# Exponentials in SBUF instead of in place in PSUM, in a gated cross-attention and mixture-of-experts kernel

## The chip, the core and the metric

The kernel runs on one core of a Trainium2 chip. The metric is the device time in microseconds. Five engines work side by side and meet through semaphores: TensorE (PE, with its weight loads PEld), VectorE (DVE), ScalarE (ACT), GpSimd (POOL) and SyncE (SP), which issues most of the transfers. "L1092" is line 1092 of the kernel before.

## What is computed

16 batch entries of 56 tokens attend to 1500 context rows each with 16 heads, then pass a mixture of 8 experts. What matters here is the attention:

```python
xn = _ln(x, ln1_s, ln1_b);  cn = _ln(context, lnc_s, lnc_b)
q = xn @ Wq;  k, v = jnp.split(cn @ Wkv, 2, axis=-1)          # 16 heads of 64
sim = jnp.einsum('bhid,bhjd->bhij', q * scale, k)             # with one null key in front
sim = jnp.where(mfull, sim, max_neg)
attn = jax.nn.softmax(sim, axis=-1)
out = jnp.einsum('bhij,bhjd->bhid', attn, v)
```

Everything is fp32 in the reference. The kernel makes each fp32 operand of a matmul into a high and a low fp16 half and adds three products.

## The kernel before

The key and value weights are folded into the queries and the output weights, so that a batch entry needs only its normalised context z (1500 rows of 128). The 1500 rows are 12 chunks of 125. For each batch entry b a **body** runs 12 **steps** c. All engines run the same bodies; an even and an odd body form one turn of a loop, and bodies at the start and the end are written out.

In step c of body b:

- TensorE (`body` of the tensor block) first computes the **scores** of the chunk two ahead (`sim`, L1410): six matmuls of 448 columns into one of two pairs of PSUM banks of S (pair c % 2). Then come the two halves of the **attention** of chunk c (`pv`, L1430, six matmuls into A), and between them, in steps 0 to 6, three **maxima** for the next batch entry (`aux`, L1469, one matmul each into one of the two banks of X). Before the maximum j it waits for the reduction j-2. Steps 7 to 11 have no maxima but some transposes and the next queries.
- ScalarE takes the exponential of the scores (`exps`, L811), 125 x 896 elements in place in PSUM, and then copies the result as fp16 into Ph (`exps_hi`, L816). Ph and Pl have four buffers.
- VectorE reduces the three maxima (L1158) and then makes the low half, Pl = S - Ph (`sub`, L1092).
- The scores of a chunk wait until the subtraction of two chunks earlier is done (`lo_done`), since it is the last reader of that bank pair.
- GpSimd normalises the context of a later batch entry: `split` (L528, L530, L536: high and low halves of z, first 8 chunks at the end of a body, the other 4 at the start of the next), `znorm` (small operations and L505), `centre` and `scale` (L516, L521: zf over 125 x 1536), `split_expert` in even bodies (L567 to L571), and `normalise` of the attention's output (L540, L542, L543). It cannot start `normalise` before the transfer of Rb has landed, and its order is fixed by the program.
- SyncE transposes the halves of z by DMA (`turn`, L407) into zTh and zTl. The first maximum of a body waits for zTh.

After every even body b >= 2 TensorE also projects the output of two batch entries (L1495 to L1497) ahead of the next body. After the last body the experts run.

The head of the kernel (the first 30 us) prepares the first batch entry on VectorE instead of GpSimd: L964, L1018 and L1027 are tensor_tensor operations of VectorE on SBUF, and L981 to L984 are small operations on the mask, first on 12 columns, later on 180. GpSimd meanwhile runs L600 and L606.

Of the kernel before, what the change touches and what calls it, by code (L numbers as in the profile page):

```python
# [5 lines left out]
def gated_cross_attention_moe_kernel(nc, x, ctx, mask, cols, rows, Wq, Wkv, Wo, wr, w1, b1, w2, b2,  # L6
# [3 lines left out]
    ALU = mybir.AluOpType  # L10
    ACT = mybir.ActivationFunctionType
    AX = mybir.AxisListType.X

    B, NQ, D = x.shape
# [7 lines left out]
    NC = 12  # L22
    CK = NKEY // NC
    R = H * NQ
    HR = R // 2
# [15 lines left out]
    PB = 4  # L41
# [15 lines left out]
    with es:  # L57
        def sb(name, shape, dt=fp32):
            return es.enter_context(nc.sbuf_tensor(name, shape, dt))

        def sem(name):
            return es.enter_context(nc.semaphore(name))
# [10 lines left out]
        ql = sb("ql", [D, 2, R], fp16)  # L73
        PP = sb("PP", [128, 2, PB, R], fp16)
        Ph, Pl = PP[0:CK, 0], PP[0:CK, 1]
        mask_s = sb("mask_s", [CK, B, NC], mybir.dt.uint8)
        maskf = sb("maskf", [CK, B, NC])
        mbias = sb("mbias", [CK, B, NC])
        mcol = sb("mcol", [CK, B, NC], fp16)
        mb = sb("mb", [CK, 2, NC])  # L80
# [106 lines left out]
        S = es.enter_context(nc.psum_tensor("S", [128, 4, 512], fp32))  # L187
# [51 lines left out]
        hi_done = sem("hi_done")  # L239
        e_done = sem("e_done")  # L240
        lo_done = sem("lo_done")
        pv_done = sem("pv_done")
# [518 lines left out]
        def _(act):  # L761
# [38 lines left out]
            def scores_of(c):  # L800
                return S[0:CK, 2 * (c % 2):2 * (c % 2) + 2, 0:HR]

            def exps(b, c, p):

                s = scores_of(c)
                act.wait_ge(sim_done, NC * b + c + 1)
                if not (isinstance(b, int) and NC * b + c < PB):
                    act.wait_ge(pv_done, NC * b + c + 1 - PB)
                if c == 0:
                    act.wait_ge(mb_done, b + 1)  # L810
                act.activation(s, s, ACT.Exp, bias=mb[:, p, c:c + 1]).then_inc(e_done, 1)  # L811

            def exps_hi(b, c):

                act.wait_ge(e_done, NC * b + c + 1)
                act.activation(Ph[:, c % PB, :].rearrange("p (a r) -> p a r", a=2), scores_of(c),  # L816
                               ACT.Copy).then_inc(hi_done, 1)

            def value_copy(k):

# [28 lines left out]
            def body(b, p, f):  # L849
                nb, np_ = b + 1, 1 - p  # L850

                for c in range(NC):
# [5 lines left out]
                    if exp_slot:  # L858
                        exps(*ahead(b, c), p if c + 2 < NC else np_)
                    if c == NC - 1 and f["main"] and f["prep"]:  # L860
                        a_copy(b, f["tail"])
                    if exp_slot:
                        exps_hi(*ahead(b, c))
# [82 lines left out]
        def _(dve):  # L946
# [141 lines left out]
            def sub(b, c):  # L1088

                k = c % PB  # L1090
                dve.wait_ge(hi_done, NC * b + c + 1)
                dve.tensor_tensor(Pl[:, k, :].rearrange("p (a r) -> p a r", a=2),  # L1092
                                  S[0:CK, 2 * (c % 2):2 * (c % 2) + 2, 0:HR],
                                  Ph[:, k, :].rearrange("p (a r) -> p a r", a=2), ALU.subtract).then_inc(lo_done, 1)

            def reciprocals(b):

# [67 lines left out]
            def body(b, p, f):  # L1165
                nb, np_ = b + 1, 1 - p
                for c in range(NC):
# [32 lines left out]
                    if (f["main"] and c + 2 < NC) or (f["prep"] and c + 2 >= NC):  # L1200
                        sub(*ahead(b, c))
# [121 lines left out]
        def _(pe):  # L1323
# [70 lines left out]
            def turned(n, p):  # L1394

                return 16 * ((n - p) // 2 + 1) if isinstance(n, int) else (n - p) * 8 + 16

            def sim(b, c, p):

                if c == 0:  # L1400
                    pe.wait_ge(slot_done, b + 1)
                    pe.wait_ge(qlo_done, 2 * b + 2)
                    for half in range(2):
                        pe.wait_ge(zth_in[p][half], turned(b, p))
                        pe.wait_ge(ztl_in[p][half], turned(b, p))
                if not (isinstance(b, int) and NC * b + c < 2):
                    pe.wait_ge(lo_done, NC * b + c - 1)
                for n, (z, q) in enumerate(((zTh, qh), (zTh, ql), (zTl, qh))):
                    for a in range(2):
                        ins = mm(S[:, 2 * (c % 2) + a, 0:HR], z[:, p, c, :], q[:, p, a * HR:(a + 1) * HR],  # L1410
                                 start=(n == 0), stop=(n == 2))
                ins.then_inc(sim_done, 1)
# [87 lines left out]
            def body(b, p, f):  # L1500
                for c in range(NC):
                    scores = f["main"] if c + 2 < NC else f["prep"]
                    if scores:
                        sim(*ahead(b, c), p if c + 2 < NC else 1 - p)
                    for part in range(3):
                        if f["prep"]:
                            aux(b, p, c, part, f)
                        if f["main"] and part < 2:
                            pv(b, c, p, f["tail"], part)
                    if f["tokens"] and c == 11:  # L1510
                        pe.wait_ge(y_done, B - 2)
                        transpose_tokens(1, 0, GT, X[:, 1])
                        transpose_tokens(2, GT, ND, X[:, 0])
                    if f["dispatch"] and c == 0:
                        route(4, 0, ND)
                    if f["dispatch"] and c == 9:
                        choose()
                    if f["dispatch"] and c == 1:
                        ranks()
                    if f["tokens"] and c == 8:  # L1520
                        pe.wait_ge(slot_done, b + 2)
                        project(b, 0)
                    if c == NC - 1 and f["y"] and not f["tokens"]:
                        pe.wait_ge(null_done, 2 * b + 6)
                        project(b, 0)
# [33 lines left out]
            def up(u, at):  # L1559

                if u < 4:
                    pe.wait_ge(lo_done, NC * B)
                else:
                    pe.wait_ge(gl_done, u - 3)
                if u < NU:
                    xh, xl = (xsT[:, i, u * TT:(u + 1) * TT] for i in range(2))
                else:
                    xh, xl = (v[:, ND * TT:NTOK] for v in (xTh, xTl))
                for f in range(FC):
                    o = S[:, u % 4, f * TT:(f + 1) * TT]  # L1570
                    ws = bass.ds(at + f * 128, 128)
                    mm(o, wh_v[:, ws], xh, start=True, stop=False)
                    mm(o, wh_v[:, ws], xl, start=False, stop=False)
                    ins = mm(o, wl_v[:, ws], xh, start=False, stop=True)
                ins.then_inc(h_ready, 1)
# [52 lines left out]
            pe.wait_ge(xs_in[0], 16)  # L1628
            pe.wait_ge(wsplit, 2 * E)
            up(0, at[0])  # L1630
            up(1, at[1])
            for u in range(NU):
                if u + 2 == NU // 2:
                    pe.wait_ge(xs_in[1], 16)
                if u + 2 < NU:
                    up(u + 2, at[u + 2])
                down(u, at[u])
                if u == U_Y:
                    project(B, 1)
                if u == U_TOK:  # L1640
                    pe.wait_ge(y_done, B)
                    transpose_tokens(3, ND, NT, X[:, 1])
# [49 lines left out]
```

## Time and profile before

| | |
|---|---|
| three runs | 678.02, 674.95 and 673.54 us, median 674.95 |
| the profiled execution's span | 671.9 us, first to last instruction |
| TensorE matmul busy | 633.7 us, 94% |
| VectorE busy | 542.7 us, 81% |
| ScalarE busy | 443.9 us, 66% |
| GpSimd busy | 421.2 us, 63% |
| granted TensorE clock, mean | 0.974 |

Of the profiled execution the page gives the span; its time with what lies around it is one of the three in the first row, which stand 1.6 to 6.1 us above that span. Matmul rows overlap one another, so that a busy TensorE is not one at its peak. Spans of GpSimd are rough.

### The profile page before, as it was taken

How to read it: one execution, taken by the hardware profiler on the slowest of the kernel's cores; microseconds unless marked ns; L12 is line 12 of the kernel's file. 1: busy time of each engine (PE TensorE's matmuls, PEld its weight loads, DVE VectorE, ACT ScalarE, POOL GpSimd, SP SyncE). 2: the span in 40 equal slices, each digit the busy share in tenths (PEclk: the TensorE clock that was granted, in tenths of full speed). 3: DMA queues.
4: the chain of work that ended last, by engine and by line, in shares of the span. 5: the costliest groups of instructions: out<-in, count | busy, mean ns of one | idle time of the engine just before them, and what ended most of it. 6: DMA issues, size and time to landing. Idle time of an engine off the chain costs nothing.

```text
span 671.9 us, 13955 instructions
## 1 busy us (share of the span) xinstructions
PE 633.7 (94%) x4558; PEld 368.7 (55%) x4558; DVE 542.7 (81%) x961; ACT 443.9 (66%) x537; POOL 421.2 (63%) x492
## 2 busy tenths in 40 slices
PE   3788999999999999999999999999999999999985
PEld 3635555556554565556555655565556554564785
DVE  5875979797889879897989798979797878866464
ACT  2405686868577766867677768676868577668653
POOL 7478635788657863686368636865659696537213
PEclk9758999999999999999999999999999999999998
DMA  9336125351719060818082613633270612003112
GB/s 249 52 102 57 38 39 59 74 93 33 90 29 140 28 93 28 128 40 93 28 100 68 72 49 78 90 45 49 59 109 28 142 28 47 29 2 83 47 50 53
DMA packets 82441, 45.62 MB, mean 68 GB/s; under 512 B 65395, under 2 KB 75699, under 8 KB 82411
## 3 DMA queue, kind: packets, MB, share of 16 engines
q1 hardware_dynamic: 81400, 44.32, 38.1%
q0 software_dynamic: 448, 0.80, 0.4%
q8 instruction: 18, 0.29, 0.2%
q10 hardware_dynamic: 562, 0.10, 0.1%
q14 instruction: 13, 0.10, 0.1%
HBM read 29.19 MB, written 2.52 MB: 47 GB/s over the span
## 4 chain that ended last, share of the span: by engine, by line
PE 57%; POOL 15%; DMA 8%; DVE 7%; issue 6%; ACT 3%; SPq 2%; POOLq 1%; DVEq 0%; ACTq 0%
PE S L1410 21%; PE A L1430 20%; PE X L1469 9%; DVE PP L1092 2%; DMA Rb<-r_scratch 2%; POOL An L540 2%; DMA S<-Af 2%; POOL z_lo L536 2%; DMA zTh<-z_hi 2%; PE A L1354 1%; POOL zf L521 1%; DMA raw<-ctx_dram 1%; POOL zf L516 1%; POOL Anl L543 1%; POOL z_hi L530 1%
## 5 line engine op out<-in xcount | busy, mean ns | idle before, releaser
L811 ACT ACTIVATE S<-S,mb 125x896 f32<-125x896 f32 x192 | 187.7, 978 | 158.2 <-PE S L1410 156.1
L1092 DVE TENSOR_TENSOR PP<-S,PP 125x896 f16<-125x896 f32 x192 | 208.3, 1085 | 56.2 <-ACT PP L816 56.0
L1158 DVE TENSOR_REDUCE mx<-X 128x1 f32<-128x500 f32 x336 | 215.6, 671 | 24.9 <-PE X L1469 18.9
L1430 PE MATMUL A<-PP,z_hi 125*128 125x448 f16 x768 | 207.8, 352 | 0.1
L816 ACT ACTIVATE PP<-S 125x896 f16<-125x896 f32 x192 | 175.7, 915 | 5.6
L1469 PE MATMUL X<-zTh,qh 128*128 128x500 f16 x336 | 130.7, 394 | 10.2 <-DVE mx L1158 6.6
L1430 PE MATMUL A<-PP,z_lo 125*128 125x448 f16 x384 | 123.6, 352 | 0.0
L1430 PEld LDWEIGHTS A<-PP,z_hi 125*128 125x128 f16 x768 | 75.0, 98 | 70.2 <-DVE PP L1092 0.6
L1410 PE MATMUL S<-qh,zTh 128*128 128x448 f16 x384 | 104.1, 352 | 2.5 <-DVE PP L1092 2.5
L1410 PE MATMUL S<-qh,zTl 128*128 128x448 f16 x384 | 104.0, 352 | 0.0
L1410 PE MATMUL S<-ql,zTh 128*128 128x448 f16 x384 | 103.9, 352 | 0.0
L540 POOL TENSOR_TENSOR An<-Af,Rb 128x896 f32<-128x896 f32 x16 | 33.4, 2085 | 75.7 <-DMA Rb<-r_scratch 75.7
L1469 PEld LDWEIGHTS X<-zTh,qh 128*128 128x128 f16 x336 | 44.1, 132 | 49.6 <-DVE mx L1158 14.5
L1410 PEld LDWEIGHTS S<-qh,zTl 128*128 128x128 f16 x384 | 37.5, 98 | 35.1
L1410 PEld LDWEIGHTS S<-ql,zTh 128*128 128x128 f16 x384 | 37.2, 97 | 35.5
L1430 PEld LDWEIGHTS A<-PP,z_lo 125*128 125x128 f16 x384 | 37.1, 97 | 32.5
L1410 PEld LDWEIGHTS S<-qh,zTh 128*128 128x128 f16 x384 | 34.7, 98 | 33.8 <-DVE PP L1092 12.4
L536 POOL TENSOR_TENSOR z_lo<-zf,z_hi 125x508 f16<-125x508 f32 (+1 forms) x31 | 50.1, 1618 | 4.6 <-POOL z_hi L530 3.7
L521 POOL TENSOR_TENSOR zf<-zf,rs 125x1536 f32<-125x1536 f32 x15 | 41.3, 2754 | 2.2 <-POOL zf L516 1.8
L516 POOL TENSOR_TENSOR zf<-raw,mu 125x1536 f32<-125x1536 f32 x15 | 41.3, 2753 | 0.2
L505 POOL TENSOR_TENSOR rs<-tmp,mhalf 125x12 f32<-125x12 f32 x15 | 34.1, 2275 | 2.2 <-POOL tmp L504 1.8
L1151 DVE BATCH_NORM_STATS2 st<-raw 125x6 f32<-125x128 f32 x168 | 34.9, 277 | 0.0
(258 smaller groups left out, 895.2 us busy)
## 6 DMA issues: line engine op xcount, KB each, us to landing
raw<-ctx_dram SPq DMA_DIRECT2D x14, 750.0 KB
Rb<-r_scratch SPq DMA_DIRECT2D x16, 448.0 KB, 3.6
wst<-in_w_dram SPq DMA_DIRECT2D x16, 256.0 KB
w<-in_w_dram SPq DMA_DIRECT2D x8, 256.0 KB
raw<-ctx_dram SPq DMA_DIRECT2D x2, 672.0 KB
early<-in_Wkv_dram SPq DMA_DIRECT2D x2, 512.0 KB, 9.3
xs_scratch<-Wo_s SPq DMA_DIRECT2D x1, 784.0 KB, 5.8
ys_scratch<-raw SPq DMA_DIRECT2D x3, 224.0 KB, 2.5
```

Of the source, the lines that this page charges most:

```text
L516: ins = pool.tensor_tensor(zf[:, :, :], raw[:, p], wide(mu[:, :]), ALU.subtract)
L521: ch.link(pool.tensor_tensor(zf[:, :, :], zf[:, :, :], wide(rs[:, :]), ALU.mult))
L536: pool.tensor_tensor(lo, z, hi, ALU.subtract).then_inc(done, 1)
L540: ch.link(pool.tensor_tensor(An[:, :, :], Af[:, :].rearrange("d (h n) -> d h n", n=NQ), Rb[:, :].rearrange("d (h n) -> d h n", n=NQ), ALU. ...
L811: act.activation(s, s, ACT.Exp, bias=mb[:, p, c:c + 1]).then_inc(e_done, 1)
L816: act.activation(Ph[:, c % PB, :].rearrange("p (a r) -> p a r", a=2), scores_of(c), ACT.Copy).then_inc(hi_done, 1)
L1092: dve.tensor_tensor(Pl[:, k, :].rearrange("p (a r) -> p a r", a=2), S[0:CK, 2 * (c % 2):2 * (c % 2) + 2, 0:HR], Ph[:, k, :].rearrange("p ( ...
L1151: ins = dve.bn_stats(st[:, k, :], raw[:, p, k, :])
L1158: dve.reduce_max(mx4[:, np_].rearrange("q k t -> q (k t)")[:, j:j + 1], X[:, j % 2, 0:KB], AX).then_inc(mx_red, 1)
L1410: ins = mm(S[:, 2 * (c % 2) + a, 0:HR], z[:, p, c, :], q[:, p, a * HR:(a + 1) * HR], start=(n == 0), stop=(n == 2))
L1430: ins = mm(A[:, a, 0:HR], z[:, p, c, :], q[:, k, a * HR:(a + 1) * HR], start=(c == 0 and n < 2), stop=(c == NC - 1 and n >= 4))
L1469: mm(X[:, j % 2, 0:KB].rearrange("p (c k) -> p c k", k=CK), qh[:, np_, t:R:RT], zTh[:, np_, blk * KC:(blk + 1) * KC, 0:CK], start=True, st ...
```

## The change

The exponential no longer writes over the scores in PSUM but into a new SBUF tensor Pf with two buffers of 896 fp32 columns. The fp16 copy and the subtraction read Pf. The waits follow: the exponential waits for the subtraction of two chunks earlier (the last reader of its Pf buffer), the copy takes over the wait for a free Ph buffer, and the scores wait for the exponential of two chunks earlier instead of its subtraction. The first expert units wait for the last exponential likewise. No engine gets an instruction more or less, or in another order.

```diff
+        Pf = sb("Pf", [CK, 2, R])
...
             def exps(b, c, p):
 
-                s = scores_of(c)
                 act.wait_ge(sim_done, NC * b + c + 1)
+                if not (isinstance(b, int) and NC * b + c < 2):
+                    act.wait_ge(lo_done, NC * b + c - 1)
+                if c == 0:
+                    act.wait_ge(mb_done, b + 1)
+                act.activation(Pf[:, c % 2, :].rearrange("p (a r) -> p a r", a=2), scores_of(c), ACT.Exp,
+                               bias=mb[:, p, c:c + 1]).then_inc(e_done, 1)
+
+            def exps_hi(b, c):
+
+                act.wait_ge(e_done, NC * b + c + 1)
                 if not (isinstance(b, int) and NC * b + c < PB):
                     act.wait_ge(pv_done, NC * b + c + 1 - PB)
-                if c == 0:
-                    act.wait_ge(mb_done, b + 1)
-                act.activation(s, s, ACT.Exp, bias=mb[:, p, c:c + 1]).then_inc(e_done, 1)
-
-            def exps_hi(b, c):
-
-                act.wait_ge(e_done, NC * b + c + 1)
-                act.activation(Ph[:, c % PB, :].rearrange("p (a r) -> p a r", a=2), scores_of(c),
-                               ACT.Copy).then_inc(hi_done, 1)
+                act.activation(Ph[:, c % PB, :], Pf[:, c % 2, :], ACT.Copy).then_inc(hi_done, 1)
...
                 dve.wait_ge(hi_done, NC * b + c + 1)
-                dve.tensor_tensor(Pl[:, k, :].rearrange("p (a r) -> p a r", a=2),
-                                  S[0:CK, 2 * (c % 2):2 * (c % 2) + 2, 0:HR],
-                                  Ph[:, k, :].rearrange("p (a r) -> p a r", a=2), ALU.subtract).then_inc(lo_done, 1)
+                dve.tensor_tensor(Pl[:, k, :], Pf[:, c % 2, :], Ph[:, k, :], ALU.subtract).then_inc(lo_done, 1)
...
                 if not (isinstance(b, int) and NC * b + c < 2):
-                    pe.wait_ge(lo_done, NC * b + c - 1)
+                    pe.wait_ge(e_done, NC * b + c - 1)
...
                 if u < 4:
-                    pe.wait_ge(lo_done, NC * B)
+                    pe.wait_ge(e_done, NC * B)
```

## Rows read from the trace of the kernel before

**Rows 1.** The page, chain of work that ended last, by engine and line.
```profile
PE S L1410 21%; PE A L1430 20%; PE X L1469 9%; DVE PP L1092 2%; DMA Rb<-r_scratch 2%; POOL An L540 2%; DMA S<-Af 2%; POOL z_lo L536 2%; DMA zTh<-z_hi 2%; PE A L1354 1%; POOL zf L521 1%; DMA raw<-ctx_dram 1%; POOL zf L516 1%; POOL Anl L543 1%; POOL z_hi L530 1%
```
**Rows 2.** Chain in order of time: start us, us, what; one step and the next.
```profile
245.86 1.14 PE S L1410 x6
...
248.56 0.22 PE X L1469
248.78 1.13 PE S L1410 x6
```
**Rows 3.** Timeline of one step (start us, us, engine), and all subtractions by line.
```profile
246.50 1.08 DVE L1092 TENSOR_TENSOR PP<-S,PP 125x896 f16<-125x896 f32 x1
247.49 2.00 DVE L1158 TENSOR_REDUCE mx<-X 128x1 f32<-128x500 f32 x3
249.41 1.08 DVE L1092 TENSOR_TENSOR PP<-S,PP 125x896 f16<-125x896 f32 x1
...
247.04 0.98 ACT L811 ACTIVATE S<-S,mb 125x896 f32<-125x896 f32 x1 [0.99 <-PE S L1410]
...
L1092 DVE TENSOR_TENSOR PP<-S,PP x192: 1071/1081/1093, 60.0 to 622.6; 125x896 f16<-125x896 f32 x192
```
**Rows 4.** Waits of TensorE's scores for VectorE: total us, times, longest us.
```profile
PEld S L1410 <- DVE PP L1092: 12.4, 36, 1.2
...
PE S L1410 <- DVE PP L1092: 2.5, 9, 0.8
```
**Rows 5.** Timeline of the kernel's head, VectorE, then GpSimd.
```profile
14.10 1.23 DVE L964 TENSOR_TENSOR xn<-x_s,mu 112x1024 f32<-112x1024 f32 x1
...
19.10 0.89 DVE L983 TENSOR_SCALAR mbias<-mbias 125x12 f32<-125x12 f32 x1
...
20.43 1.75 DVE L1018 TENSOR_TENSOR zf<-zf,rs 125x1536 f32<-125x1536 f32 x1
...
26.15 1.21 DVE L1027 TENSOR_TENSOR z_lo<-zf,z_hi 125x1016 f16<-125x1016 f32 x1
...
34.24 0.25 DVE L983 TENSOR_SCALAR mbias<-mbias 125x180 f32<-125x180 f32 x1
...
13.83 2.29 POOL L600 TENSOR_TENSOR rs<-tmp,mhalf 125x12 f32<-125x12 f32 x1 [2.15 <-DVE tmp L1007]
...
18.92 1.04 POOL L606 TENSOR_TENSOR xTl<-xT,xTh 128x448 f16<-128x448 f32 x1
...
20.58 2.49 POOL L606 TENSOR_TENSOR xTl<-xT,xTh 128x448 f16<-128x448 f32 x1
```
**Rows 6.** Timeline of two bodies: the long operations of GpSimd, one subtraction.
```profile
246.29 2.75 POOL L516 TENSOR_TENSOR zf<-raw,mu 125x1536 f32<-125x1536 f32 x1
249.22 2.75 POOL L521 TENSOR_TENSOR zf<-zf,rs 125x1536 f32<-125x1536 f32 x1 [0.18 <-POOL zf L516]
...
282.67 2.75 POOL L516 TENSOR_TENSOR zf<-raw,mu 125x1536 f32<-125x1536 f32 x1
...
283.56 1.08 DVE L1092 TENSOR_TENSOR PP<-S,PP 125x896 f16<-125x896 f32 x1
```
**Rows 7.** Turn of a body: timeline rows, transposes to landing (us), first maximum in the chain.
```profile
261.48 1.08 DVE L1092 TENSOR_TENSOR PP<-S,PP 125x896 f16<-125x896 f32 x1
...
261.83 2.08 POOL L540 TENSOR_TENSOR An<-Af,Rb 128x896 f32<-128x896 f32 x1 [9.86 <-DMA Rb<-r_scratch]
...
268.88 2.12 POOL L536 TENSOR_TENSOR z_lo<-zf,z_hi 125x1016 f16<-125x1016 f32 x1 [0.18 <-POOL z_hi L530]
...
303.55 2.12 POOL L536 TENSOR_TENSOR z_lo<-zf,z_hi 125x1016 f16<-125x1016 f32 x1 [0.18 <-POOL z_hi L530]
...
zTh<-z_hi SPq DMA_TRANSPOSE x32, 3.4
...
274.69 0.38 PE L1469 MATMUL X<-zTh,qh 128*128 128x500 f16 x1
...
311.61 0.21 PE X L1469
```
**Rows 8.** The activation of t7, by line: ns min/median/max, first and last start.
```profile
L895 ACT ACTIVATE P<-t,shift x16: 290/292/293, 72.4 to 606.1; 128x7 f32<-128x7 f32 x16
```

## Prediction

> **What bounds the kernel now.** I read the chain of waits first, as a share of the span by engine and line, and then the same chain in order of time. The chain is mostly TensorE: scores (L1410), attention (L1430) and maxima (L1469) make up half of it and the subtraction L1092 stands at 2% [rows 1]. In order of time one step of the first seven of a batch entry is a closed row of TensorE pieces: 1.14 us of scores, then three maxima of some 0.22 us with two halves of attention between them, and the next step starts 2.92 us after the last (245.86 to 248.78) with nothing in between [rows 2]. So in these steps TensorE has no idle time to give away.
>
> Next I read VectorE in the same stretch on the timeline. Its step is one subtraction of 1.08 us and three reductions in 2.00 us. They overlap at their ends, and each row starts where the one before it is ending [rows 3]. VectorE is therefore as full as TensorE: its next subtraction comes 2.91 us after the last. TensorE needs those reductions, because X has two banks and maximum j waits for reduction j-2. Whatever holds VectorE in these seven steps holds TensorE soon after. In the last five steps there are no maxima and VectorE has holes, so there a late subtraction is covered by the two steps that its chunk runs ahead.
>
> ScalarE stands idle 0.99 us before the exponential of such a step, waiting for the scores [rows 3]. GpSimd is off the chain in the steps, but its work is long single operations.
>
> **The change, part by part.** No instruction is added, removed or put elsewhere; 192 exponentials, 192 copies and 192 subtractions get other operands and waits.
>
> *The wait of the scores moves from the subtraction to the exponential.* This frees the bank pair two operations earlier. What it can give is what TensorE waits for the subtraction today: 2.5 us of matmul idle in total, 12.4 us if all the idle time of the weight loads is counted [rows 4]. These are the bounds, and they overlap, because a weight load waits while the matmul before it still runs. I take 5 us, nearer the matmul's own row.
>
> *The exponential and the copy.* The exponential now waits for the subtraction of two chunks earlier, which in the steps of [rows 2, 3] has finished nearly a step before; a delay there of up to a step is covered. The exponential writes SBUF instead of PSUM and the copy reads SBUF. The only activation of the loop that reads a data tile from SBUF, seven elements of t7, takes 292 ns in all [rows 8]. If all of that came on top of the copy, ScalarE would lose 0.29 us in a step, under an idle time of 0.99 us [rows 3]; from below it is nothing. I cost it at nothing. If the cover were gone, in the last five steps, 5 x 0.29 x 16 = 23 us would be the extreme.
>
> *The subtraction's own duration.* Today it reads one PSUM and one SBUF operand, 896 elements in 1.08 us. The nearest row with both in SBUF is L1027, also fp16 from fp32 minus fp16: 1016 elements in 1.21 us at a time when GpSimd ran nothing [rows 5]. Scaled, 896/1016 x 1.21 = 1.07 us. So by itself it costs the same.
>
> *The subtraction beside GpSimd.* This is the part that decides. At the head of the kernel the two engines work on SBUF at once, and the rows show what happens. GpSimd's L606 takes 1.04 us at 18.92 and 2.49 us at 20.58, for the same shape. The second lies under VectorE's L1018, a tensor_tensor with both inputs in SBUF, from 20.43 to 22.18; it ends 0.89 us behind it, as if it had begun when L1018 was done [rows 5]. The other way round, VectorE's L983 on 12 elements takes 0.89 us at 19.10 and ends with the L606 of 18.92 to 19.96, where 180 elements take 0.25 us later [rows 5]. So each of the two can be made to wait for the end of the other's instruction. Today no subtraction of the loop is in that position, since one input is in PSUM: its 192 rows lie between 1071 and 1093 ns whatever GpSimd does [rows 3]. After the change all 192 have both inputs in SBUF.
>
> What these rows leave open is whether a two-input subtraction is itself held, since L983 has one tensor input. The Trainium skill (SBUF — State Buffer, section "Who interferes with whom") says that a VectorE instruction with two SBUF inputs contends with a GpSimd instruction that reads SBUF, and that whichever comes second waits for the whole of the first. By that rule both prices below are paid and the sum is the 734 us; if only GpSimd were held, as the two L606 rows show by themselves, it would be the 696 us of the first rival. On the side of GpSimd the trace agrees with that rule (2.49 against 1.04 us).
>
> Now the price, from two bodies of the steady state. In each of these bodies GpSimd runs L516 and L521 over 1536 elements, 2.75 us each [rows 6].
> - Odd body: L516 runs 246.29 to 249.04 and the subtraction wants to start at 246.50. It waits 2.54 us. L521 is then held until the subtraction ends, at about 250.1, and runs to 252.85. VectorE does its three reductions (about 1.9 us) and comes with the next subtraction at 252.0: 0.9 us more. From the 3.4 us TensorE is spared 0.4, since the first reduction of the row at 247.49 [rows 3] ends at about 248.16 and the maximum that waits for it starts at 248.56 [rows 2]. Cost 3.0 us.
> - Even body: L516 starts at 282.67, 0.89 us before a subtraction (283.56): 1.86 + 0.9 - 0.4 = 2.4 us.
>
> Then the turn. In the last five steps GpSimd goes from L540 at 261.83 through five wide operations to L536, which ends at 271.00; SyncE then issues the transpose of zTh, which lands 3.4 us after its issue in the median, at about 274.5, and the first maximum of the next body starts at 274.69 [rows 7]. There are 0.2 us to spare. Four subtractions fall into this chain, each 1.08 us. The first, at 261.48, holds L540 by 0.7 us; the others either hold the next operation by up to a whole subtraction or are themselves held. Following the order through, L536 ends 3.4 us later, or 4.7 us where a close race at L543 goes to VectorE. That makes the first maximum of the next body late by 3.2 to 4.5 us; I take 3.2. After an even body the projection lies before the next maximum: L536 ends at 305.67, the transpose would land at about 309.2, and the first maximum starts at 311.61 [rows 7]. That covers 2.4 of some 2.9 us and leaves 0.5 us.
>
> Sum per pair of bodies: 3.0 + 2.4 + 3.2 + 0.5 = 9.1 us. 14 bodies (b = 0 to 13) have L516 and L521 beside subtractions, that is 7 pairs: 64 us. Less the gain of 5: 59 us. The profiled span of 671.9 becomes 731, and with the 3 us by which the median of the runs (674.95) stands above the span, 734 us.
>
> Bounds of this part. From below nothing, if the engines pass each other. From above: laying the timelines of both engines over each other, 101 of the 192 subtractions of 60.0 to 622.6 us [rows 3] start inside a GpSimd operation over 0.3 us long, and their waits to its end sum to 109 us. If all of that reached TensorE, 784 us.
>
> **The rivals.**
> - *Only one side is held.* If GpSimd wins its races, the turn costs nothing and the steps 7 x 5.4 - 5 = 33 us: 708 us. For it: GpSimd starts its next operation 0.18 us after the last [rows 7], so it is often first. If VectorE is never held, the steps cost nothing and the turn 7 x 3.7 - 5 = 21 us: 696 us. Against the first stand the 0.2 us of cover, against the second L983.
> - *The engines pass each other.* Then only the scores' earlier release counts and the kernel is faster: 675 - 5 = 670 us, 663 at best. For it: at 14.10 L964, with two SBUF inputs, runs through GpSimd's L600 (13.83 to 16.12) in a plain 1.23 us [rows 5]. Against: L600 reads 12 elements and spends its time computing; L606, which streams 448, was held. It decides where a held subtraction costs under the 0.4 us of room.
> - *Everything counts.* Each wait of the 109 us reaches TensorE, 784 us; against it, the holes of VectorE in the last five steps.
> - *ScalarE becomes the bound* in the last five steps: half of the 23 us, 682 us.
>
> **How the numbers follow.** Chances: my forecast 0.58, one side only 0.22, pass each other 0.10, everything 0.08, ScalarE 0.02. The time is that of the forecast, 734 us. Low end: the cheaper one-sided case, 696. High end: the turn at its dear branch (1.3 us longer) after all 14 bodies, 18 us, and no gain from the scores, 5 us: 757. Outside lie the passing case, the full ceiling and a little more, 0.2 in all. About 1% is what a measurement of this kernel tells from no change: 668 to 682. The passing case lies half below that and half in it, 0.05 and 0.05; ScalarE adds 0.01 to the same and 0.01 to slower; the rest is slower, 0.89.
>
> **What would show it.** In the profile after: L1092's successor no longer at 1.08 us but spread from 1.08 to over 3, mean near 1.6; L521 and the wide GpSimd rows longer or later; TensorE waiting on VectorE's reductions in the first steps beside L516, and on zTh at the heads of even bodies; waits of scores on the subtraction gone. Wrong would be shown by 192 subtractions at an even 1.08 us, or by long ones with a TensorE that doesn't wait.

## The result and the profile after

| | before | after |
|---|---|---|
| median of the runs | 674.25 us (671.03 to 678.02, 4 runs) | 740.72 us (737.88 to 741.19, 4 runs) |
| span of the profiled execution | 671.9 us | 735.4 us |
| VectorE busy | 542.7 us | 616.0 us |
| GpSimd busy | 421.2 us | 519.6 us |
| ScalarE busy | 443.9 us | 455.9 us |
| granted TensorE clock, mean | 0.974 | 0.966 |

The changed kernel is slower: ratio 1.0986, 95% interval 1.0956 to 1.1015. The lines have moved: the subtraction L1092 is now L1094, the copy L816 is L819, and GpSimd's L516, L521, L536, L540 are L517, L522, L537, L541.

The chain of work that ended last, on the page of the kernel after, by engine and then by line, beside [rows 1]:

```profile
PE 31%; POOL 26%; DVE 14%; issue 12%; DMA 11%; ACT 3%; SPq 2%; POOLq 1%; DVEq 0%; ACTq 0%
PE A L1430 10%; PE S L1410 10%; PE X L1469 6%; DVE mx L1158 5%; DVE PP L1094 5%; POOL An L541 4%; DMA Rb<-r_scratch 3%; POOL z_lo L537 3%; DMA zTh<-z_hi 3%; POOL Anh L543 2%; DMA S<-Af 2%; POOL Anl L544 1%; POOL z_hi L531 1%; POOL xs_scratch L699 1%; DMA r_scratch<-R 1%
```

TensorE's scores, attention and maxima were half of the chain and are a quarter; VectorE and GpSimd have 40% between them. The costliest groups of the same page (line, engine, operation, shape, count | busy us, mean ns of one | idle us before them and what ended it):

```profile
L811 ACT ACTIVATE Pf<-S,mb 125x896 f32<-125x896 f32 x192 | 192.7, 1004 | 204.6 <-PE S L1410 198.8
L1094 DVE TENSOR_TENSOR PP<-Pf,PP 125x896 f16<-125x896 f32 x192 | 285.9, 1489 | 33.7 <-ACT PP L819 33.3
...
L819 ACT ACTIVATE PP<-Pf 125x896 f16<-125x896 f32 x192 | 182.2, 949 | 7.1
L1469 PE MATMUL X<-zTh,qh 128*128 128x500 f16 x336 | 134.2, 404 | 57.4 <-DVE mx L1158 29.4
...
L522 POOL TENSOR_TENSOR zf<-zf,rs 125x1536 f32<-125x1536 f32 x15 | 49.7, 3316 | 2.2 <-POOL zf L517 1.8
```

Before, the subtraction and the maxima read:

```profile
L1092 DVE TENSOR_TENSOR PP<-S,PP 125x896 f16<-125x896 f32 x192 | 208.3, 1085 | 56.2 <-ACT PP L816 56.0
...
L1469 PE MATMUL X<-zTh,qh 128*128 128x500 f16 x336 | 130.7, 394 | 10.2 <-DVE mx L1158 6.6
```

No instruction was added, yet 192 subtractions are busy for 77.6 us more (285.9 - 208.3). All their durations after, in ns, least, median and most, beside the last row of [rows 3]:

```profile
L1094 DVE TENSOR_TENSOR PP<-Pf,PP x192: 1073/1101/3529, 57.2 to 684.1; 125x896 f16<-125x896 f32 x192
```

```profile
PE X L1469 <- DVE mx L1158: 29.4, 38, 3.3
PE X L1469 <- DMA zTh<-z_hi: 26.1, 9, 5.9
```

Before, these were 6.6 and 2.7 us. The wait of the scores for the subtraction [rows 4] is gone from the list.

One meeting in an odd body, where [rows 3, 6] show before: the timeline after, first VectorE, then GpSimd (start us, us):

```profile
268.19 2.56 DVE L1094 TENSOR_TENSOR PP<-Pf,PP 125x896 f16<-125x896 f32 x1
270.67 1.86 DVE L1158 TENSOR_REDUCE mx<-X 128x1 f32<-128x500 f32 x3
272.45 1.85 DVE L1094 TENSOR_TENSOR PP<-Pf,PP 125x896 f16<-125x896 f32 x1
...
267.05 2.75 POOL L517 TENSOR_TENSOR zf<-raw,mu 125x1536 f32<-125x1536 f32 x1
269.98 3.38 POOL L522 TENSOR_TENSOR zf<-zf,rs 125x1536 f32<-125x1536 f32 x1 [0.18 <-POOL zf L517]
```

The subtraction of 268.19 lies under L517, which ends at 269.80; it ends 0.95 us after that, much as if it had begun there, 1.5 us late. L522 in turn takes 0.63 us more than 2.75, and ends at 273.36; the next subtraction, of 272.45, ends 0.94 us later. L522 held it for 0.77 us. The chain in order of time of the same stretch says that this reaches TensorE and, at its end, the turn:

```profile
268.19 0.81 DVE PP L1094
...
272.45 0.81 DVE PP L1094
...
277.00 0.21 DVE R L1099
...
278.84 3.55 DMA Rb<-r_scratch
...
282.66 2.62 POOL An L541
...
294.51 3.21 DMA zTh<-z_hi
...
297.97 0.40 PE X L1469
```

Before, this part of a body was TensorE's alone [rows 2]. Now the late subtractions make the reciprocal L1099 late, that the transfer of Rb, that GpSimd's normalisation, that zTh, and that the first maximum of the next body.

The length of each body shows where the time came from. The table is worked out from the starts of the copy of A into Af (L1143) at the end of every body; body i lies between the copies of i-1 and i.

```
body         1    2    3    4    5    6    7    8    9   10   11   12   13   14   15
before    34.6 34.2 36.9 34.6 36.3 34.1 36.3 34.2 36.3 34.1 36.3 34.2 38.2 39.3 27.6
after     36.8 42.0 44.2 38.3 38.3 39.2 38.4 38.3 38.3 40.6 38.3 39.7 43.3 46.9 29.4
more       2.2  7.8  7.3  3.7  2.0  5.1  2.1  4.1  2.0  6.5  2.0  5.5  5.1  7.6  1.8
```

The differences sum to 64.8 us, the span's to 63.5: nearly all of the loss is in the bodies, less 1.4 us by which the first copy comes earlier.

TensorE's idle time before the maxima grew by 47.2 us (57.4 - 10.2), which is less than the loss. TensorE is also busy for 16.4 us more (650.1 - 633.7), and part of that goes with its granted clock. Before, it is 1.00 (2.4 GHz) in each of the 15 bodies. After, it falls to 0.50 (1.2 GHz) for some us in six of them: to 0.96 in the mean of bodies 2, 3, 6, 10 and 12, and to 0.93 in body 14. Each time TensorE had just waited, or was still waiting, 2.06 to 5.9 us for zTh; but after the waits of 2.42, 2.43 and 2.00 us in bodies 4, 8 and 13 the clock stayed at 1.00. Rows: body 6 before; then after, body 6, body 8 and 2 us of body 6 behind its wait (start:end, length, busy time and count of PE, PEld, DVE, ACT and POOL, granted clock, DMA share, GB/s):

```profile
273.68:307.83 34.15, 33.95 (x224) 18.30 (x223) 30.37 (x52) 25.23 (x30) 26.19 (x28) 1.00 0.52 80
...
295.29:334.50 39.21, 36.04 (x234) 18.96 (x233) 35.21 (x53) 25.95 (x30) 33.67 (x29) 0.96 0.50 72
372.85:411.11 38.26, 34.58 (x234) 18.49 (x233) 35.14 (x53) 25.96 (x30) 32.89 (x29) 1.00 0.46 74
300.00:302.00 2.00, 2.00 (x7) 0.85 (x6) 2.00 (x4) 0.00 (x0) 1.26 (x5) 0.50 0.87 297
```

An estimate of the price, from the lengths of these six bodies times the missing part of the clock in each: at most 11.5 of the 64.8 us. That the waits made the clock fall is read from their order in time and was not tried by a run.

### The profile page after: what moved, and what is told of

It reads as the page before. It is cut to its first block, busy times and chain, and to the rows that moved or that the text cites. A ratio compares the mean times of both kernels' runs of the same rounds, so it can differ in the third digit from the quotient of the medians.

```text
span 735.4 us, 14145 instructions
## 1 busy us (share of the span) xinstructions
PE 650.1 (88%) x4558; PEld 371.0 (50%) x4558; DVE 616.0 (84%) x961; ACT 455.9 (62%) x537; POOL 519.6 (71%) x492
## 4 chain that ended last, share of the span: by engine, by line
PE 31%; POOL 26%; DVE 14%; issue 12%; DMA 11%; ACT 3%; SPq 2%; POOLq 1%; DVEq 0%; ACTq 0%
PE A L1430 10%; PE S L1410 10%; PE X L1469 6%; DVE mx L1158 5%; DVE PP L1094 5%; POOL An L541 4%; DMA Rb<-r_scratch 3%; POOL z_lo L537 3%; DMA zTh<-z_hi 3%; POOL Anh L543 2%; DMA S<-Af 2%; POOL Anl L544 1%; POOL z_hi L531 1%; POOL xs_scratch L699 1%; DMA r_scratch<-R 1%
## 5 line engine op out<-in xcount | busy, mean ns | idle before, releaser
L811 ACT ACTIVATE Pf<-S,mb 125x896 f32<-125x896 f32 x192 | 192.7, 1004 | 204.6 <-PE S L1410 198.8
L1094 DVE TENSOR_TENSOR PP<-Pf,PP 125x896 f16<-125x896 f32 x192 | 285.9, 1489 | 33.7 <-ACT PP L819 33.3
L1430 PE MATMUL A<-PP,z_hi 125*128 125x448 f16 x768 | 211.8, 358 | 1.1 <-DVE PP L1094 1.1
L819 ACT ACTIVATE PP<-Pf 125x896 f16<-125x896 f32 x192 | 182.2, 949 | 7.1
L1469 PE MATMUL X<-zTh,qh 128*128 128x500 f16 x336 | 134.2, 404 | 57.4 <-DVE mx L1158 29.4
L1430 PE MATMUL A<-PP,z_lo 125*128 125x448 f16 x384 | 125.9, 358 | 0.0
L541 POOL TENSOR_TENSOR An<-Af,Rb 128x896 f32<-128x896 f32 x16 | 40.1, 2507 | 78.2 <-DMA Rb<-r_scratch 78.2
L537 POOL TENSOR_TENSOR z_lo<-zf,z_hi 125x508 f16<-125x508 f32 (+1 forms) x31 | 62.9, 2030 | 4.6 <-POOL z_hi L531 3.7
L522 POOL TENSOR_TENSOR zf<-zf,rs 125x1536 f32<-125x1536 f32 x15 | 49.7, 3316 | 2.2 <-POOL zf L517 1.8
L1410 PEld LDWEIGHTS S<-qh,zTh 128*128 128x128 f16 x384 | 36.7, 99 | 26.8 <-issue 2.6
L517 POOL TENSOR_TENSOR zf<-raw,mu 125x1536 f32<-125x1536 f32 x15 | 43.0, 2867 | 0.2
L506 POOL TENSOR_TENSOR rs<-tmp,mhalf 125x12 f32<-125x12 f32 x15 | 36.0, 2400 | 2.2 <-POOL tmp L505 1.8
```

Source lines behind the costliest of these rows:

```text
L506: ins = pool.tensor_tensor(r, t1, mhalf[0:m.shape[0], 0:n], ALU.pow)
L517: ins = pool.tensor_tensor(zf[:, :, :], raw[:, p], wide(mu[:, :]), ALU.subtract)
L522: ch.link(pool.tensor_tensor(zf[:, :, :], zf[:, :, :], wide(rs[:, :]), ALU.mult))
L537: pool.tensor_tensor(lo, z, hi, ALU.subtract).then_inc(done, 1)
L541: ch.link(pool.tensor_tensor(An[:, :, :], Af[:, :].rearrange("d (h n) -> d h n", n=NQ), Rb[:, :].rearrange("d (h n) -> d h n", n=NQ), ALU. ...
L811: act.activation(Pf[:, c % 2, :].rearrange("p (a r) -> p a r", a=2), scores_of(c), ACT.Exp, bias=mb[:, p, c:c + 1]).then_inc(e_done, 1)
```

## The experiments

The first four ran beside the kernel before at 675.02 us, the last two beside it at 674.62 us.

**One SBUF input instead of two.** The kernel after, with a VectorE instruction in the subtraction's place that reads Pf alone:

```diff
-                dve.tensor_tensor(Pl[:, k, :], Pf[:, c % 2, :], Ph[:, k, :], ALU.subtract).then_inc(lo_done, 1)
+                dve.tensor_reduce(Pl[:, k, :], Pf[:, c % 2, :].unsqueeze(2), AX, ALU.max).then_inc(lo_done, 1)
```

> The changed kernel, with the subtraction replaced by a VectorE reduction over a last axis of length one, which has the same 896 outputs and about the same duration but reads Pf alone: one SBUF input. Pl is then a rounded copy of Pf, so the low half is left out. Exponential, copy, waits and the early release of the scores are those of the change. Theory (two SBUF inputs and GpSimd hold each other): the loss goes and the early release remains, 665 to 675 us. Rival (the SBUF operands of ScalarE or the moved waits cost the time): stays near 740 us. The time against 674 us is also the price of the release, which I put at 5 us.

Measured: 674.14 us, ratio 0.9991 (0.9964 to 1.0018). By line, in the trace of this kernel:

```profile
L1094 DVE TENSOR_REDUCE PP<-Pf x192: 1067/1078/1089, 58.8 to 622.5; 125x896 f16<-125x896 f32 x192
```

```profile
L1469 PE MATMUL X<-zTh,qh 128*128 128x500 f16 x336 | 130.8, 395 | 14.3 <-DVE mx L1158 9.4 <-DMA zTh<-z_hi 3.1 <-DVE ql L1120 1.8
...
L1410 PE MATMUL S<-qh,zTh 128*128 128x448 f16 x384 | 104.0, 352 | 0.0
```

The spread is gone and so is the whole loss, although Pf, the moved waits and ScalarE's dearer operations (exponential 1003 ns, copy 949 ns, as after) are all still there. So ScalarE's cost is hidden. And the early release gives nothing: the 2.5 us for which matmuls of the scores waited are now 0.0, but the maxima wait 14.3 us in place of 10.2, 4.1 us more, so that the time that TensorE saved at the scores seems to be spent before the maxima.

**Two SBUF inputs alone.** The other way round, the kernel before, where the exponential stays in PSUM with all waits as they were, and only the subtraction's place gets two SBUF inputs (Pf is here a tensor that is filled once):

```diff
+        Pf = sb("Pf", [CK, 2, R])
...
+            ch.link(dve.memset(Pf[:, :, :], 0.0))
...
-                dve.tensor_tensor(Pl[:, k, :].rearrange("p (a r) -> p a r", a=2),
-                                  S[0:CK, 2 * (c % 2):2 * (c % 2) + 2, 0:HR],
-                                  Ph[:, k, :].rearrange("p (a r) -> p a r", a=2), ALU.subtract).then_inc(lo_done, 1)
+                dve.tensor_tensor(Pl[:, k, :], Pf[:, c % 2, :], Ph[:, k, :], ALU.mult).then_inc(lo_done, 1)
```

> The kernel before, with exponential, copy and all waits as they were; only the subtraction is replaced by a product of Ph with a tile of zeros in SBUF, so that it has two SBUF inputs. The low half is zero, which leaves it out. Theory: the whole loss comes back by this alone, 735 to 750 us, a little over the changed kernel since the scores still wait for the slower operation. Rival (ScalarE or the waits): stays near 674 us.

Measured: 741.5 us, ratio 1.0969 (1.0915 to 1.1023), the loss of the whole change. The durations spread as after:

```profile
L1094 DVE TENSOR_TENSOR PP<-Pf,PP x192: 1069/1110/3051, 59.2 to 689.9; 125x896 f16<-125x896 f32 x192
```

Together the two runs settle the cause: two SBUF inputs in one VectorE instruction, and nothing else of the change. This run lacks the early release, and in its trace the scores wait 8.1 us for the subtraction; yet it takes the time of the kernel after, which again gives the release no value that its interval (3.6 us either way) could tell.

**The steps freed, and the turn freed.** Two kernels that take the second SBUF input away in one place only, to split the loss as the prediction did. In the first, the steps in which zf is made:

```diff
+                if 2 <= c <= 8:
+                    dve.tensor_reduce(Pl[:, k, :], Pf[:, c % 2, :].unsqueeze(2), AX, ALU.max).then_inc(lo_done, 1)
+                else:
                     dve.tensor_tensor(Pl[:, k, :], Pf[:, c % 2, :], Ph[:, k, :], ALU.subtract).then_inc(lo_done, 1)
```

> The changed kernel with the one-input reduction of e1 in steps 0 to 6 only (chunks 2 to 8, low half left out there); steps 7 to 11 keep the subtraction with two SBUF inputs. What is left of the loss is that of the turn. Theory by the terms of the prediction: 674 - 5 + 26 = 695 us. Rival (only the steps are held): near 670 us; rival (the turn is all): near 740 us.

In the second, with `if not 2 <= c <= 8`, the other steps, in which most of the turn's GpSimd work lies:

> The mirror image of e3: the one-input reduction in steps 7 to 11 (chunks 9, 10, 11, 0 and 1, low half left out there), the subtraction with two SBUF inputs in steps 0 to 6. What is left is the loss of the steps. Theory by the terms of the prediction: 674 - 5 + 38 = 707 us. The losses of e3 and e4 against e1 should add up to that of the changed kernel within 10 us, if the two places are independent.

Measured: 702.36 us with the steps freed, ratio 1.039 (1.0339 to 1.0441), that is 27 us over before; 722.04 us with the turn freed, ratio 1.0678 (1.0624 to 1.0731), 47 us. The waits of the first, from the trace of its longest run (707.5 us):

```profile
PE X L1472 <- DMA zTh<-z_hi: 19.6, 9, 4.7
...
PE X L1472 <- DVE mx L1161: 9.0, 13, 3.0
```

and of the second:

```profile
PE X L1472 <- DVE mx L1161: 39.7, 40, 3.4
...
PE X L1472 <- DMA zTh<-z_hi: 7.1, 7, 3.0
```

Each place makes its own kind of wait, as predicted: the turn zTh, the steps the reductions. But 27 and 47 are 74 us, some 8 more than both places cost together; with the other place present, the steps add 38.4 us (740.7 - 702.4) and the turn 18.7 (740.7 - 722.0). They overlap, and the chain of the kernel with the turn freed shows how:

```profile
350.75 0.81 DVE PP L1097
...
351.75 0.21 DVE R L1102
...
357.40 2.62 POOL An L541
...
367.19 3.29 DMA zTh<-z_hi
```

zTh is late here although most of the turn's subtractions hold nothing: the steps started the turn late, by way of the reciprocal L1102. (The subtraction of chunk 8, made in step 6, is still beside L541, which takes 2.62 us instead of 2.08 [rows 7].) A late step can therefore be paid for again at the turn; with the turn freed, zTh is waited for 7.1 us against 2.7 before, which is over half of the 8. That the rest of the overlap has this cause too is not shown.

**zf in quarters.** If a subtraction waits for the rest of one GpSimd instruction, shorter ones should cost it less. The kernel after, with both operations on zf cut into four:

```diff
-                ins = pool.tensor_tensor(zf[:, :, :], raw[:, p], wide(mu[:, :]), ALU.subtract)
+                for k in range(0, NC, 3):
+                    ins = pool.tensor_tensor(zf[:, k:k + 3, :], raw[:, p, k:k + 3],
+                                             mu[:, k:k + 3].unsqueeze(2).broadcast_to([CK, 3, D]), ALU.subtract)
```

(and the scaling alike).

> The changed kernel, with each of GpSimd's two operations on zf (125 x 1536) cut into four of 125 x 384; the computation is whole. Theory (a subtraction waits for the end of the one GpSimd instruction that it meets): a wait beside zf is at most some 0.7 us instead of up to 2.75, so the longest subtractions beside zf shrink from about 3.5 us to under 1.9, and some 1.5 us of each of 14 bodies come back: 715 to 725 us. Rival (what counts is GpSimd's total work, whatever its pieces): 740 us or a little more for the added starts.

Measured: 749.01 us, ratio 1.1079 (1.1036 to 1.1122), slower than the uncut kernel. Timeline of one body:

```profile
351.08 4.03 POOL L518 TENSOR_TENSOR zf<-raw,mu 125x384 f32<-125x384 f32 x4
...
352.22 1.42 DVE L1099 TENSOR_TENSOR PP<-Pf,PP 125x896 f16<-125x896 f32 x1
...
355.29 4.03 POOL L525 TENSOR_TENSOR zf<-zf,rs 125x384 f32<-125x384 f32 x4 [0.18 <-POOL zf L518]
...
355.35 1.72 DVE L1099 TENSOR_TENSOR PP<-Pf,PP 125x896 f16<-125x896 f32 x1
...
358.77 1.50 DVE L1099 TENSOR_TENSOR PP<-Pf,PP 125x896 f16<-125x896 f32 x1
```

and the waits of this kernel:

```profile
PE X L1474 <- DMA zTh<-z_hi: 32.0, 12, 5.9
PE X L1474 <- DVE mx L1163: 15.0, 26, 3.0
```

The subtraction's wait did shrink, to at most 1.72 - 1.08 = 0.64 us here, and the maxima wait 15.0 us for reductions instead of 29.4. But now a subtraction gets in between the pieces: four of them take 4.03 us, where one whole operation took 2.75 or 3.38. (Four that meet no subtraction take 3.18 us, at 43.46, so that 0.43 us of it are the added starts.) zTh comes later, 32.0 us of waits instead of 26.1, and the projection L1500 waits 7.7 us for GpSimd's Anl instead of 2.1. Together that takes back 11.5 of the 14.4 us: GpSimd pays most of what VectorE saves. The expectation that only VectorE's side matters, 715 to 725 us, failed, and the rival, by which GpSimd's whole time counts, held, though 749 is more than its "little more" than 740. Why the kernel is even 8 us slower than the uncut one is not shown. Of the 12.1 us between the two spans, 5.3 lie ahead of the first copy of A into Af, and TensorE is busy for 7.1 us more (657.2 - 650.1) at a granted clock of 0.952 instead of 0.966; the one run at 0.97 took 743.91 us.

**zf only written.** The two operations on zf become fills of 1.38 us each, which read nothing:

```diff
-                ins = pool.tensor_tensor(zf[:, :, :], raw[:, p], wide(mu[:, :]), ALU.subtract)
+                ins = pool.memset(zf[:, :, :], 0.0)
...
-                ch.link(pool.tensor_tensor(zf[:, :, :], zf[:, :, :], wide(rs[:, :]), ALU.mult))
+                ch.link(pool.memset(zf[:, :, :], 0.0))
```

> The changed kernel, with GpSimd's two operations on zf replaced by one memset of zf each (half as long, and they write SBUF without reading it); the normalised context is left out, so z is zero. Subtractions keep two SBUF inputs. Theory (only GpSimd instructions that read SBUF are in the way): subtractions beside these memsets last 1.08 us and the loss of the odd bodies' steps is gone; the weight split and the turn remain: 695 to 715 us. Rival (any GpSimd instruction is in the way): subtractions beside the memsets stretch up to 2.4 us, 715 to 730 us.

Measured: 720.26 us, ratio 1.0657 (1.0625 to 1.069). The timeline of one meeting:

```profile
339.94 1.38 POOL L517 MEMSET zf<- 125x1536 f32 x1
...
341.09 1.08 DVE L1094 TENSOR_TENSOR PP<-Pf,PP 125x896 f16<-125x896 f32 x1
...
341.47 1.38 POOL L522 MEMSET zf<- 125x1536 f32 x1 [0.15 <-POOL zf L517]
```

The subtraction starts inside the first fill and the second starts inside the subtraction, and all three keep their plain durations. So it is with each of the 13 subtractions of this trace that start inside such a fill: all take 1.08 us. What holds a two-input subtraction is thus GpSimd's reading of SBUF, not its being busy. That agrees with the Trainium skill (SBUF — State Buffer, section "Who interferes with whom"), which exempts a GpSimd instruction that only writes. The time came out above the range expected and within that of the rival, which the rows rule out. These two operations are worth only 740.7 - 720.3 = 20 us, a little over half of what the steps add (38.4); and the fills are also 2.7 us shorter per body, so that 20 is rather too much for the holding alone. The rest of the steps' loss would then come from GpSimd's other reading work in them; that is argued, and no run took it apart.

## Why the prediction was right or wrong

- **The subtraction's own duration, and ScalarE: right.** 1073 ns at the least against the 1.07 us scaled from [rows 5]. The copy went from 915 to 949 ns and the exponential from 978 to 1004, within the bound, and without effect.
- **Less the gain of 5 us from the scores' early release: wrong.** The run with one SBUF input gives 0 (by its interval between 2.4 us faster and 1.2 slower than before). The step that failed was to take idle time of one wait as time that the kernel would gain. In the seven full steps VectorE is as full as TensorE, as the prediction itself had read, so that scores which start earlier only meet the reductions earlier. Since the other misses below cancel, it is what is left of the miss on the span: 59 us forecast, 63.5 measured.
- **Odd steps, 3.0 us: too dear.** They cost about 1.9: 1.48 us held by L517 and 0.77 by L522, less the 0.4 spared. The prediction laid the new waits over the timeline of before, where L516 starts 0.21 us ahead of the subtraction [rows 3, 6]. After, L517 comes behind that subtraction and starts 1.14 us ahead of the next, since GpSimd itself had been held on the way (L537 at 258.08 takes 2.08 us for a shape that took 1.15). A hold moves the phase of the next meeting.
- **The turn after an odd body, 3.2 us: too dear; after an even body, 0.5 us: nothing to see in the steady bodies.** In five bodies the first maximum waits 2.42 to 2.44 us for zTh, as at 297.97:

```profile
297.97 0.40 PE L1469 MATMUL X<-zTh,qh 128*128 128x500 f16 x1 [2.43 <-DMA zTh<-z_hi]
```

- **Even steps, 2.4 us: too dear where the clock stayed up.** The even bodies 4 and 8, at a granted clock of 1.00, are 3.7 and 4.1 us longer; less the 2.4 of the turn, 1.3 to 1.7 us are left. The even bodies 6, 10 and 12, at 0.96, are 5.1 to 6.5 us longer.
- **The granted clock: a term that the prediction did not have.** It took TensorE's speed as given. The lower clock in six bodies costs up to the 11.5 us estimated above.
- **Sum per pair, 9.1 us, taken seven times: right in total only.** In the steady bodies 5 to 12 a pair costs 7.3 us, with three of the four even bodies at the lower clock; at full clock it is about 6 (2.0 and 3.7 to 4.1). Bodies 2 and 3 cost 15.1 and bodies 13 to 15 together 14.5. There GpSimd has more to do (gates and expert weights early, the experts' rows late), and its reading work is now held by the subtractions that it meets; the clock fell in bodies 2, 3 and 14. In the chain of body 2 one GpSimd operation follows another:

```profile
154.05 3.38 POOL zf L522
...
157.76 1.74 POOL wst L568
...
166.98 2.95 POOL An L541
...
179.08 3.25 DMA zTh<-z_hi
```

and the first maximum of body 3 waits 4.0 us for zTh, that of body 14 5.9 us. The prediction priced two steady bodies and multiplied; the bodies at both ends, where GpSimd has no gap to be late in, were not priced. The lower steady price on one side, the dearer ends and the clock on the other cancel by luck: 64 us were summed, 63.4 are in the table with the earlier first copy (64.8 - 1.4). That the head and tail bodies are dearer for this reason is read from the trace and was not tried by a run.
- **Steps and turn added up as independent: wrong.** Alone they cost 47 and 27 us, not 38 and 26, and together 66.
- **The ceiling of 784 us: counted too low.** The timelines of before give 126 subtractions that start inside a GpSimd operation over 0.3 us long, and 133 us of waits, not 101 and 109. The forecast does not rest on it.

## What to carry to other kernels

Before an operand is moved from PSUM to SBUF, count the SBUF inputs of every VectorE instruction that reads it: with two, it and a GpSimd instruction that streams from SBUF can hold each other, and here 192 such subtractions beside GpSimd's work cost 10%, while the same move under a one-input instruction cost nothing. Where GpSimd's result has a due time, cutting its operations shorter moved most of the wait from VectorE to GpSimd; what took the wait away in these runs was a second operand in PSUM, as before, a single SBUF input, or a GpSimd operation that reads nothing. A wait that goes away is worth something only if the engine that it held has nothing else to wait for right after. And waits of TensorE can cost more than their length, where its granted clock falls after them, as in six bodies here.

## What the runs showed that was not expected

Small GpSimd operations are held like long ones. The seven elements of t, before and after, by line:

```profile
L558 POOL TENSOR_TENSOR t<-mneg,mx x16: 203/212/215, 59.4 to 582.5; 128x7 f32<-128x7 f16 x16
```

```profile
L559 POOL TENSOR_TENSOR t<-mneg,mx x16: 208/1058/1063, 56.7 to 641.6; 128x7 f32<-128x7 f16 x16
```

The median is five times what it was, and it lies in the turn's chain. The ceiling of the prediction had counted only GpSimd operations over 0.3 us; on GpSimd's side the short ones count too.

A long GpSimd operation need not hold a subtraction. L506 raises 12 elements per partition to a power; it reads and writes SBUF and takes 2.27 us, and the subtraction that starts inside it keeps its plain time:

```profile
264.08 2.27 POOL L506 TENSOR_TENSOR rs<-tmp,mhalf 125x12 f32<-125x12 f32 x1 [0.18 <-POOL tmp L505]
265.27 1.08 DVE L1094 TENSOR_TENSOR PP<-Pf,PP 125x896 f16<-125x896 f32 x1
```

All 13 subtractions of this trace that start inside L506 take 1.08 us. L506 itself can be held: at 301.50, where it starts under a subtraction, it takes 2.94 us. The prediction's reading of L600 in the head, of the same shape, fits these rows. The sentence of the Trainium skill on the whole of the first instruction (SBUF — State Buffer, section "SBUF: two separate sides") is not borne out for such a one, by 1.08 us measured under 2.27.
